# A separate image buffer, earlier row loads and a new order of VectorE and SyncE work in a two-layer adapter kernel

**Profile.** The page is one execution under the profiler, slowest core; times in us unless marked ns, Lnnn a source line. Parts: engine busy times, 40 slices in busy tenths (PEclk is TensorE's granted clock), DMA queues, the critical chain, the costliest instruction groups (busy, mean ns, idle before and its releaser), DMA issues.

```text
span 1435.3 us, 16147 instructions
## 1 busy us (share of the span) xinstructions
PE 1379.5 (96%) x6024; PEld 1132.4 (79%) x6024; DVE 924.7 (64%) x1015; ACT 533.9 (37%) x587; POOL 79.2 (6%) x163
## 2 busy tenths in 40 slices
PE   6997779999999999999999999999999999999999
PEld 5786557887887778788888888888888888888887
DVE  5775567777776788765754556665664566666663
ACT  3553333433223444333323434333333444333331
POOL 2001111000001000000101000000101000000000
PEclk9999899999999999999999999999999999999999
DMA  9785646589899889746766344546765344446642
GB/s 346 278 270 201 235 143 198 160 306 300 276 358 357 294 293 299 240 140 194 256 213 200 102 147 132 177 141 195 260 220 181 116 145 134 158 147 200 199 159 81
DMA packets 95997, 303.20 MB, mean 211 GB/s; under 512 B 12720, under 2 KB 14000, under 8 KB 95920
## 3 DMA queue, kind: packets, MB, share of 16 engines
q1 hardware_dynamic: 90144, 290.57, 60.2%
q0 software_dynamic: 5776, 11.61, 2.7%
HBM read 246.55 MB, written 55.57 MB: 210 GB/s over the span
## 4 chain that ended last, share of the span: by engine, by line
PE 83%; DMA 6%; DVE 4%; issue 3%; ACT 1%; SPq 1%; POOLq 1%; POOL 0%; ACTq 0%; DVEq 0%
PE acc L568 25%; PE acc L569 25%; PE acc L570 25%; DMA w_two<-w 3%; PE down_ps L526 2%; PE acc L548 2%; PE down_ps L527 2%; DMA images<-b_rows 1%; DVE w_one L733 1%; DMA b_rows<-b 1%; DVE bg_lo L770 1%; DMA bg_raw<-w_rows 1%; PE image_ps L516 1%; PE image_ps L510 1%; PE image_ps L511 1%
## 5 line engine op out<-in xcount | busy, mean ns | idle before, releaser
L568 PE MATMUL acc<-x_hi,w_hi 128*128 128x512 f32 x1792 | 704.8, 393 | 18.0 <-DVE x_lo L765 16.6
L569 PE MATMUL acc<-x_lo,w_hi 128*128 128x512 f32 x1792 | 701.7, 392 | 0.0
L570 PE MATMUL acc<-x_hi,w_lo 128*128 128x512 f32 x1792 | 700.9, 391 | 0.0
L607 ACT ACTIVATE w_hi<-w_one 128x1024 fp32r<-128x1024 f32 x224 | 237.3, 1059 | 678.8 <-PE acc L570 603.1
L568 PEld LDWEIGHTS acc<-x_hi,w_hi 128*128 128x128 f32 x1792 | 339.3, 189 | 91.5 <-issue 15.2
L743 DVE TENSOR_TENSOR w_lo<-w_one,w_hi 128x1024 fp32r<-128x1024 f32 x224 | 274.2, 1224 | 208.4 <-ACT w_hi L607 208.1
L569 PEld LDWEIGHTS acc<-x_lo,w_hi 128*128 128x128 f32 x1792 | 338.9, 189 | 72.8 <-issue 1.5
L570 PEld LDWEIGHTS acc<-x_hi,w_lo 128*128 128x128 f32 x1792 | 338.5, 189 | 71.8
L765 DVE TENSOR_TENSOR x_lo<-x_stage,x_hi 128x1024 fp32r<-128x1024 f32 x80 | 96.1, 1222 | 44.1 <-ACT x_hi L626 44.0
L802 DVE SCALAR_TENSOR_TENSOR sums<-acc,bias_sb,sums 128x512 f32<-128x512 f32 x128 | 95.7, 748 | 36.7 <-PE acc L548 35.9
L626 ACT ACTIVATE x_hi<-x_stage 128x1024 fp32r<-128x1024 f32 x80 | 83.3, 1056 | 88.1 <-DVE x_stage L759 71.1
(11 more groups left out here) (56 smaller groups left out, 600.5 us busy)
## 6 DMA issues: line engine op xcount, KB each, us to landing
w_one<-w SPq DMA_DIRECT2D x128, 512.0 KB, 5.4
w_one<-w_sums SPq DMA_DIRECT2D x96, 512.0 KB, 3.3
w_two<-w SPq DMA_DIRECT2D x64, 512.0 KB, 7.5
x_stage<-x SPq DMA_DIRECT2D x64, 512.0 KB, 4.3
out<-sums SPq DMA_DIRECT2D x128, 256.0 KB, 4.2
w_sums<-w_one SPq DMA_DIRECT2D x40, 512.0 KB, 4.8
resident<-x SPq DMA_DIRECT2D x32, 512.0 KB, 7.5
bg_raw<-w_rows SPq DMA_DIRECT2D x32, 512.0 KB, 4.8
```

Of the source, the lines that this page charges most:

```text
L568: pe.matmul(ps[:, :], w_hi[ws][:, c, :], hi, start=(c == 0), stop=False)
L569: pe.matmul(ps[:, :], w_hi[ws][:, c, :], lo, start=False, stop=False)
L570: mm = pe.matmul(ps[:, :], w_lo[ws][:, c, :], hi, start=False, stop=(c == H - 1))
L607: act.activation(w_hi[s % W_PARTS][:, :, :], w_one[s % W_ONES][:, :, :], ACT.Copy).then_inc(w_hi_ready, 1)
```

**Starting point.**

| what | value |
|---|---|
| time, median of 3 runs | 1438.99 us (1438.91 to 1439.38) |
| the profiled execution | 1437.27 us, span 1435.3 us |
| TensorE matmul, busy | 1379.5 us (96%) |
| VectorE, busy | 924.7 us (64%) |
| ScalarE, busy | 533.9 us (37%) |
| GpSimd, busy | 79.2 us (6%) |
| DMA, mean | 211 GB/s |
| chain that ended last | PE 83%, DMA 6%, DVE 4%, issue 3% |

**Reference program.**

```python
x = x + einsum('bnr,bor->bno', einsum('bni,bri->bnr', x, B0[ids0]), A0[ids0])
base = einsum('bti,oi->bto', x, W) + b
h = einsum('bti,bir->btr', x, lora_As[ids1])
x = x + base + einsum('btr,bro->bto', h, lora_Bs[ids1]) * 2
```

**Change tried.** Rows and image get a buffer each. The matmul on the rows moves from the tile after an image into the image's fifth chunk. GpSimd loads the next rows once that matmul has used the old ones, and stores the old image afterwards. VectorE copies an image one tile after its last chunk, where it was two. `across` moves into a corner of a buffer that is free at that time. SyncE issues loads of x ahead of the weights of the same tile, and all chunks of the first group two tiles ahead. VectorE's sums and splits of x are spread so that a tile has one of them; the chunks of later groups go into tiles 0, 2, 4 and 6 of a product, and the image chunks alternate between two and three to a tile.

```diff
-X_SUM_AT = (2, 4, 5, 6)
+X_SUM_AT = (1, 3, 5, 6)
 X_SPLIT_AT = (2, 4, 7, 7)
...
-        places = (0, 2, 4, 5)
+        places = (0, 2, 4, 6)
...
-        counts = (2, 2, 2, 3, 2, 3, 2, 3, 2, 3, 3, 2, 3)
+        counts = (2, 3, 2, 3, 2, 3, 2, 3, 2, 3, 2, 3, 2)
...
-            across = sb("across", [P, P], F32, early)
+            image = sb("image", [P, T], F32, early)
...
-        image = b1_rows
+        across = sums[1][:, H - 1, T - P:T]
...
 # SyncE
                 keep_sum(s + 1)
+                if o in X_LOAD_AT and p + 1 < PRODUCTS * GROUPS:
+                    load_x(p + 1, X_LOAD_AT.index(o))
                 if s + W_ONES < STEPS:
                     load_w(s + W_ONES)
...
-                if o in X_LOAD_AT and p + 1 < PRODUCTS * GROUPS:
-                    load_x(p + 1, X_LOAD_AT.index(o))
...
                 for z in background(s + 2):
-                    if z < IMAGE:
+                    if s + 2 < PER_GROUP:
                         load_bg(z)
                 for z in background(s + 3):
-                    if z >= IMAGE:
+                    if s + 3 >= PER_GROUP:
                         load_bg(z)
...
 # GpSimd
                 if j:
-                    keep_image(j - 1)
-                    pool.wait_ge(image_stored, DMA * j)
+                    pool.wait_ge(b1_rows_used, j)
...
             for j in range(4):
                 load_rows(j)
+                if j:
+                    keep_image(j - 1)
...
 # TensorE, in multiply_chunk
                     mm.then_inc(bg_used, 1)
+                    if k == 4:
+                        pe.wait_ge(across_ready, 1)
+                        pe.wait_ge(b1_rows_loaded, NB * DMA * (j + 1))
+                        pe.matmul(ps[:, :], across, b1_rows[:, :], start=False, stop=False).then_inc(b1_rows_used, 1)
                     return
...
-            def end_image(j):
-                pe.wait_ge(across_ready, 1)
-                pe.wait_ge(b1_rows_loaded, NB * DMA * (j + 1))
-                pe.matmul(image_ps[j % 2][:, :], across[:, :], b1_rows[:, :],
-                          start=False, stop=True).then_inc(image_done, 1)
...
 # VectorE
+                if o == 0 and s:
+                    split_x(p, 3)
                 if s >= 1:
                     add(s - 1)
...
-                if s - 2 in IMAGE_LAST:
-                    j = IMAGE_LAST[s - 2]
-                    dve.wait_ge(image_done, j + 1)
+                if s - 1 in IMAGE_LAST:
+                    j = IMAGE_LAST[s - 1]
+                    dve.wait_ge(bg_used, 8 * (j + 1))
+                    if j:
+                        dve.wait_ge(image_stored, DMA * j)
                     dve.tensor_copy(image[:, :], image_ps[j % 2][:, :]).then_inc(image_ready, 1)
...
                     split_x(p + 1, 2)
-                    split_x(p + 1, 3)
```

More of the change, by code:

```diff
@@ L232, in build @@
         rank_sum = sb("rank_sum", [2 * R, T], F32)
-        sb("after_images", [P, P], F32)
+        sb("after_images", [P, 4 * P], F32)
         identity_sb = sb("identity_sb", [P, P], F32R)
@@ L236, in build @@
         ids_sb = sb("ids_sb", [1, 2, NB], I32)
-        image = b1_rows
         mask_sb = sums[1][:, 0, 0:P]
-        a1_cols = sums[1][:, CH:H, :].rearrange("p o t -> p (o t)")
+        across = sums[1][:, H - 1, T - P:T]
+        a1_cols = sums[1][:, CH - 1:H - 1, :].rearrange("p o t -> p (o t)")
         acc = [bank(f"acc{k}") for k in range(BANKS)]
@@ L258, in build @@
         a0_ready = sem("a0_ready")
-        image_done = sem("image_done")
+        b1_rows_used = sem("b1_rows_used")
         image_ready = sem("image_ready")
@@ L474, in keep_image @@
                 pool.dma_start(images[:, T * j:T * (j + 1)], image[:, :]).then_inc(image_stored, DMA)
+            pool.dma_start(identity_sb[:, :], identity).then_inc(identity_loaded, DMA)
             pool.dma_start(ids_sb[:, 0, :], ids0).then_inc(ids_loaded, DMA)
             pool.dma_start(ids_sb[:, 1, :], ids1).then_inc(ids_loaded, DMA)
-            pool.dma_start(identity_sb[:, :], identity).then_inc(identity_loaded, DMA)
             pool.wait_ge(ids_loaded, 2 * DMA)
@@ L488, in _ @@
                     load_down(FIRST[s + 4])
-                if s - 2 in IMAGE_LAST and IMAGE_LAST[s - 2] == 3:
+                if s - 1 in IMAGE_LAST and IMAGE_LAST[s - 1] == 3:
                     keep_image(3)
@@ L515, in multiply_chunk @@
                             pe.matmul(part, wa[1], identity_sb[:, :], start=False, stop=False)
-                        mm = pe.matmul(ps[:, :], wa[0], lo[:, u, :], start=False, stop=False)
+                        mm = pe.matmul(ps[:, :], wa[0], lo[:, u, :], start=False, stop=(c == C - 1))
                     mm.then_inc(bg_used, 1)
+                    if k == 4:
+                        pe.wait_ge(across_ready, 1)
+                        pe.wait_ge(b1_rows_loaded, NB * DMA * (j + 1))
+                        pe.matmul(ps[:, :], across, b1_rows[:, :], start=False, stop=False).then_inc(b1_rows_used, 1)
                     return
@@ L582, in step @@
                         multiply_chunk(zs[2])
-                    if c == 6 and s - 1 in IMAGE_LAST:
-                        end_image(IMAGE_LAST[s - 1])
             for s in range(5):
@@ L859, in _ @@
                     dve.wait_ge(mask_loaded, DMA)
-                    dve.tensor_tensor(across[:, :], down_ps[:, 0:P], mask_sb, ALU.mult).then_inc(across_ready, 1)
-                if s - 2 in IMAGE_LAST:
-                    j = IMAGE_LAST[s - 2]
-                    dve.wait_ge(image_done, j + 1)
+                    dve.tensor_tensor(across, down_ps[:, 0:P], mask_sb, ALU.mult).then_inc(across_ready, 1)
+                if s - 1 in IMAGE_LAST:
[3 more added lines that the diff above has]
+                        dve.wait_ge(image_stored, DMA * j)
                     dve.tensor_copy(image[:, :], image_ps[j % 2][:, :]).then_inc(image_ready, 1)
-                if s - 1 in IMAGE_LAST and IMAGE_LAST[s - 1] == 3:
-                    dve.wait_ge(bg_used, IMAGE)
-                    dve.memset(f32(down[:, :, 2:4, :, :]), 0.0)
+                    if j == 3:
+                        dve.memset(f32(down[:, :, 2:4, :, :]), 0.0)
                 if s - 1 in LAST:
```

**Predicted.** The prediction took TensorE to bound the kernel, nearly always busy outside the image phase. Its terms, 20 + 4 + 2 - 3 = 23 us, came off 1439 to give 1416 us, with 1410 to 1426 in 8 of 10.

**After the run.** Run time went down by 2.4%.

The changed kernel took 1405.24 us (median of 4 runs, 1403.16 to 1407.60) against 1439.18 us for the kernel before: a ratio of 0.9764, 95% interval 0.9747 to 0.9781, so 34.0 us less (31.5 to 36.4). The profiled execution took 1404.95 us with a span of 1403.0 us, 32.3 us shorter than the span before.

What follows compares the result with a forecast made beforehand.

Steps and rivals of the forecast that it cites:

- The main cause, the rows: Image phase: TensorE's three waits in end_image for adapter rows vanish once the image has its own buffer; 20.0 us won.
- part of the 5.8 us of waits for bg_lo: 2: TensorE's waits for bg_lo: lighter VectorE tiles and steadier chunks may take part of 5.8 us; 2 won, an estimate.
- The clock: Matmuls at half clock after the two long row waits return to full clock; about 4 us won.
- The added wait: Tile 5, chunk 4: the rows' matmul waits for across, some 2.8 us, perhaps half a microsecond more in clock; 3 lost.
- The rivals: Strongest: SyncE waits for x before issuing weights, stopping TensorE at 27 product changes; 40 us lost, 1456; given little, slower 0.04.
- The denser loads: Image phase: loads at about 280 GB/s throughout give back some of the gain; called more likely, no size given.

**Why the prediction was right on the rows and wrong on the size.**

The forecast was 1416 us, 1410 to 1426; measured were 1405.24 us. The direction and the main cause were right: the waits for the adapter rows, 20.0 us, are gone. The gain was put at 23 us where 34.0 came (32.3 between the two profiled executions), because the other waits, of which 2 us were to go, fell by 10.7 us.

**The main cause, the rows.** The forecast said that three waits of TensorE for the second adapter's rows, 20.0 us, would vanish once rows and image had a buffer each. They did: none is left, and the row loads of the second to fourth image are issued at least 15 us before their use, where in the kernel before the last load of the second was issued 5.4 us before it. With only the separate buffer, the earlier matmul on the rows and the earlier row loads, the kernel took 1410.54 us, by the ratio 29.2 us (26.5 to 31.9) less than before; with everything but that it took 1431.29 us, 7.3 us (5.2 to 9.5) less, and the waits for the rows stood at 25.1 us. So this part makes most of the gain; which of its pieces is needed was not tried.

**The step that failed: "part of the 5.8 us of waits for bg_lo: 2".** This term, the forecast's only gain from the lighter VectorE tiles and the steadier chunks, was mis-sized. Between the two traces the waits other than those for rows and `across` fell from 32.5 to 21.8 us, by 10.7: the line that the forecast took fell from 5.8 to 0.4, and the lines that it passed over fell by 5.3 in sum. Among these were a wait of 2.8 us for `x_lo` in tile 16, which stood in a line with the 13.7 us before the first matmul, one for `down` of 2.9 us in tile 19, and a second line for `bg_lo`, with 2.3.

They did not hang on the rows: with only the separate buffer and the earlier row loads and matmul, waits of 2.2, 3.7 and 3.3 us remained in tiles 16, 19 and 20. The runs tell what removed each.

- The one for `x_lo` came from three chunks in the tile where a product begins. With the old number of image chunks per tile put back alone it returned with 2.2 us; all three traces with the old numbers have it, the four with the new ones do not.
- The one for `down` fell to 1.7 or 1.8 us wherever VectorE's x work was spread, and was 2.9 to 3.7 us wherever it was not; with VectorE's old order put back alone it rose from 1.8 to 3.6 us.
- The one for `bg_lo` in tile 20 had to do with SyncE's order: with that put back alone it rose from 0.4 to 1.7 us. It was 3.3 us before, and what took the other half stays open.
- Three waits of about 0.85 us in the second group came back with VectorE's old order, which there included the old places of the chunks.

**The clock.** The forecast gave 4 us back from the matmuls that run at half clock after long waits. TensorE's busy time fell by 5.4 us: right in kind, 1.4 too low. In the kernel before, the granted clock was half behind each of the three row waits, behind the wait for `bg_lo` in tile 20 and once in the second group; in the changed kernel it is half behind the wait for `w_lo` in tile 3, behind that for `across` and once in the second group. So four such stretches went, where the forecast priced two, and two came that were not there. After the row wait of 7.08 us the matmuls before the change ran 0.43 us apart at a granted clock of 0.50 (1.2 GHz), 0.23 us when the full 2.4 GHz was back. The row of that stretch (columns as in the rows of stretches above, the granted clock third from the end):

```profile
124.95:129.10 4.15, 4.15 (x8) 2.63 (x9) 0.69 (x1) 0.73 (x1) 0.00 (x0) 0.50 0.63 250
```

The Trainium skill, "TensorE: Matmul & The Clock Gate" (Part 1), names the same two levels, 1.2 and 2.4 GHz; the trace agrees, with 0.50 and 1.00. The busy share of TensorE rose only from 96% to 98%: the Trainium skill, "Trainium Kernel Development and Optimization" (Performance Expectations), calls matmul busy time a bad measure of how close a kernel is to its limit, because matmuls are pipelined. This trace agrees: a matmul's own span of 0.39 us covers the start of the next one, 0.23 us later. The slow stretches count as busy too.

**The added wait.** The forecast saw that the matmul on the rows, moved into tile 5, would wait for `across`, which VectorE makes only after it has split a later chunk. It counted one split, 1.23 us, in a wait of 2.8, and took 3 us with the clock (its terms add up to 3.3). The wait was 3.7 us: VectorE was late and split two chunks in a row first, 2.35 us from 64.49 us on, and a stretch at half clock followed, from 67.6 to 70.9 us, which the 5.4 us above are already net of. The chain of the changed kernel there (start, us, what):

```profile
65.63 1.22 DVE bg_lo L767
66.85 0.21 DVE sums L859
67.06 0.04 issue
67.10 1.67 PE image_ps L522 x2
68.77 0.43 PE acc L567
```

With the old number of image chunks per tile put back alone, the first such matmul comes a tile later; the wait and the slow stretch were gone, 2.2 us for `x_lo` in tile 16 came back with a slow stretch of their own, and the kernel took 1400.96 us. So this line of the change probably cost more than it won; the intervals of the two ratios overlap.

**The sum by measured terms**: 20.0 for the rows, 10.7 for other waits, 5.4 for the clock, less 3.7 for `across`: 32.4 us, but for rounding the difference of the spans. The forecast had 20, 2, 4 and 3 in their place.

**A part that the forecast passed over.** The identity is now loaded first, and the first matmul started 1.8 us sooner. Nothing of that was left by tile 3, where the lead was -0.3 us: TensorE waited 2.7 us there for `w_lo`. The kernel before had a wait for `w_lo` of 1.4 us, a tile later.

**The rivals.** SyncE's loads of x ahead of the weights did not hold TensorE up at changes of product; the only wait for weights is that of tile 3. The denser loads were no limit where they were densest: 302 GB/s from 100 to 128 us with TensorE busy throughout.

**What to carry to other kernels.**

A buffer used for an input and for the result made from it puts store, load and landing into one chain; a second buffer and a load issued at the last use take the chain off the path. Before pricing what else a change may win, split every line of the waits in that stage into its single waits and ask of each what ends it: the small waits beside those for the rows added up to a third of this gain (10.7 of 32.4 us). An engine that prepares several streams in one order should not have, ahead of work needed early in a tile, a piece whose buffer is freed only within that tile.

**What the runs showed of the hardware that was not expected.**

Nearly equal waits had different ends. In the kernel before with only the separate buffer and the earlier row loads and matmul put in, TensorE waited 2.24 us in tile 16, and the granted clock stayed at 1.00; in the changed kernel with the old number of image chunks per tile it waited 2.25 us at the same place and ran at 0.50 right after. The two rows, one of each kernel in this order (us from start to end, length, then busy us and instructions of TensorE, its weight loads, VectorE, ScalarE and GpSimd, then granted clock, DMA share, GB/s):

```profile
162.50:167.00 4.50, 4.50 (x22) 3.75 (x23) 4.24 (x5) 0.99 (x2) 0.00 (x0) 1.00 0.79 266
```

```profile
164.00:167.00 3.00, 3.00 (x10) 2.42 (x9) 2.97 (x4) 0.60 (x1) 0.00 (x0) 0.50 0.93 325
```

The first has 22 matmuls in 4.5 us, the second 10 in 3.0. Within the one trace of the kernel before it is the same: behind a wait of 2.56 us in tile 17 the granted clock fell to 0.50 (200.8 to 204.2 us), behind one of 2.94 us in tile 19 it stayed at 1.00. So what a wait of this length costs beyond itself is not fixed by its length alone; what decides it stays open.
